# Layer 0 experts moved from the edge-routing loop to a sorted stage of their own behind the gates

## What was changed

The experts leave the loop, which is then `routing_graph`. The normalized rows are stored to HBM untransposed (t_row) instead of transposed (t_hT). `hot` gets two buffers, and `hoth`, the one-hot of the upper part that `wide` is made from, moves from SBUF to a PSUM bank. Behind the gates come `dispatch` with 4 experts (28 units of places in the first half, 27 used in the second) and `routed_experts`, 55 units of 256 rows, where each row appears under its two chosen experts. There the first product is in float32, and the second in three float32r passes of high and low parts; before it was the other way round. `add_experts` goes.

```diff
             def rows(n, k):
                 wait(act, h_turned, n - 3)
+                if t_h is not None:
+                    if isinstance(n, int):
+                        wait(act, h_stored[k % 4], n // 4 * 16)
+                    else:
+                        act.wait_ge(h_stored[k % 4], (n - k) * 4 + k // 4 * 16)
                 nc.scalar.activation(h[k % 4][:, :], X[:, at(n), :], ACT.Identity, bias=nmr[:, at(n)],
                                      scale=rstd[:, at(n)]).then_inc(h_ready, 1)
...
             def store(n, k):
-                if k % 2 == 0:
-                    return
-                if t_hT is not None:
-                    sp.wait_ge(hT_ready, n + 1)
-                    pair = n // 2 if isinstance(n, int) else (n - k) // 2 + k // 2
-                    sp.dma_start(t_hT[at(pair), :, :].rearrange("a p (k c) -> (a p) k c", k=KD),
-                                 hT[k // 2][:, :, :]).then_inc(hT_stored[k // 2], 16)
-                rows(n, k)
+                if t_h is not None:
+                    sp.wait_ge(h_ready, n + 1)
+                    sp.dma_start(t_h[at(n, P), :], h[k % 4][:, :]).then_inc(h_stored[k % 4], 16)
+                if k % 2 == 1:
+                    rows(n, k)
...
-        hot = m.sb("hot", [P, T, L3], F32R)
+        hot = [m.sb(f"hot{s}", [P, T, L3], F32R) for s in range(2)]
...
-        hoth = m.sb("hoth", [P, T, H3])
+        hoth = m.ps("hoth", [P, T, H3])
...
-            def load_raw(i):
-                wait(act, hT_ready, i)
-                act.dma_start(raw[:, :, :].rearrange("p k c -> p (k c)"),
-                              t_hT[at(i), :, :].rearrange("a p c -> (a p) c")).then_inc(raw_in, 16)
-            def mark(n, half):
-                tiles = range(half * TH, half * TH + TH)
-                for t in tiles:
-                    nc.scalar.activation(hot[:, t, :], iota[:, :], ACT.Abs,
+            def mark(n, s):
+                wait(act, summed, (n - 1) * NC)
+                for t in range(T):
+                    nc.scalar.activation(hot[s][:, t, :], iota[:, :], ACT.Abs,
                                          bias=places.lo[:, at(n * T + t)], scale=-1.0).then_inc(apart_ready, 1)
-                act.wait_ge(apart_ready, n * T + (half * TH + TH))
-                of = hot[:, half * TH:half * TH + TH, :]
-                nc.scalar.activation(of, of, ACT.Relu, bias=1.0, scale=-1.0).then_inc(hot_ready, 1)
-            def gelu(i, e):
-                u_ = i * EX0 + e
-                wait(act, y_made, u_ - 1)
-                for k in range(M0):
-                    if k % 2 == 0:
-                        act.wait_ge(hid_made, u_ * M0 + (k + 2))
-                    nc.scalar.activation(hid[e % 2][:, k, :], psH[k // 2][:, k % 2, :], ACT.Gelu,
-                                         bias=b1[:, e, k:k + 1]).then_inc(hid_ready, 1)
-            def group(n, s, i, j):
+                for half in range(2):
+                    act.wait_ge(apart_ready, n * T + (half * 4 + 4))
+                    of = hot[s][:, half * 4:half * 4 + 4, :]
+                    nc.scalar.activation(of, of, ACT.Relu, bias=1.0, scale=-1.0).then_inc(hot_ready, 1)
+            def group(n, s):
...
-            def hidden(i, e):
-                u_ = i * EX0 + e
-                pe.wait_ge(hT_ready, i + 1)
-                for j in range(M0):
-                    if j % 2 == 0:
-                        wait(pe, hid_ready, u_ * M0 + (j - 2))
-                    for k in range(KD):
-                        for a, b in PASSES:
-                            done = nc.tensor.matmul(psH[j // 2][:, j % 2, :], w1[a][:, e, k, j * P:(j + 1) * P],
-                                                    hT[b][:, k, :], start=k == 0 and (a, b) == PASSES[0],
-                                                    stop=k == KD - 1 and (a, b) == PASSES[-1])
-                    done.then_inc(hid_made, 1)
-            def rows_of(i, e):
-                u_ = i * EX0 + e
-                pe.wait_ge(hid_ready, u_ * M0 + M0)
-                wait(pe, y_ready, u_)
-                for q in range(2):
-                    for k in range(M0):
-                        done = nc.tensor.matmul(psY[:, q, :], hid[e % 2][:, k, q * P:(q + 1) * P],
-                                                w2[:, e, k, :], start=(k == 0), stop=(k == M0 - 1))
-                done.then_inc(y_made, 1)
-            def group(n, s, i, j):
+            def group(n, s):
...
-                                    sums[:, b, 0:H3 * SC], hot[:, t, b * P:(b + 1) * P],
+                                    sums[:, b, 0:H3 * SC], hot[s][:, t, b * P:(b + 1) * P],
...
-def add_experts(nc, prefix, X, GT, t_y):
...
-                    for q in range(2):
-                        b = n * 2 + q
-                        if e > 0:
-                            dve.wait_ge(added, n * (2 * EX0) + (2 * e + q - 1))
-                        nc.vector.scalar_tensor_tensor(X[:, at(b), :], y[s][:, e, q, :].unsqueeze(1),
-                                                       GT[:, at(b), e], X[:, at(b), :],
-                                                       ALU.mult, ALU.add).then_inc(added, 1)
...
+def routed_experts(nc, prefix, X, t_row, t_ys, slot, gsel, ids, eid, ident, w1_in, w2, b1, b2):
+    with ExitStack() as stack:
+        m = Mem(nc, stack, prefix)
+        UH = HB + EX0 - 1
+        UNITS = 2 * UH - 1
+        R = 8
+        Y = 4
+        HELD = 3
+        rows = [m.sb(f"rows{r}", [P, 2, D]) for r in range(R)]
+        hT = [m.sb(f"hT{s}", [P, KD, W]) for s in range(2)]
+        full = m.sb("full", [P, M0, W])
+        hid = [[m.sb(f"hid{s}{k}", [P, M0, W], F32R) for k in range(2)] for s in range(2)]
+        held = [m.sb(f"held{k}", [P, KD, F0]) for k in range(HELD)]
+        y = [m.sb(f"y{s}", [P, 2, D]) for s in range(2)]
+        back = [m.sb(f"back{k}", [P, 2, D]) for k in range(Y)]
+        psT = [m.ps(f"psT{s}", [P, KD, W]) for s in range(2)]
+        psH = [m.ps(f"psH{j}", [P, 512]) for j in range(M0)]
+        psY = [m.ps(f"psY{s}", [P, 2, D]) for s in range(2)]
+        block = stack.enter_context(nc.Block())
+        BLOCKS = VB + 1
+        FIRST = UH + R
+        def steps(stages):
+            for u in range(UNITS + 1):
+                for lag, stage in stages:
+                    if 0 <= u - lag < UNITS:
+                        stage(u - lag)
+        def chosen(eng, u):
+            return at(eng.value_load(eid[0:1, u:u + 1], min_val=0, max_val=EX0 - 1))
+        @block.gpsimd
+        def _(pool):
+            def take(u):
+                wait(pool, turned, u - R + 1)
+                for q in range(2):
+                    pool.indirect_dma_start(
+                        out=rows[u % R][:, q, :], out_offset=None, in_=t_row,
+                        in_offset=bass.IndirectOffsetOnAxis(ap=ids[:, 2 * u + q:2 * u + q + 1], axis=0),
+                    ).then_inc(landed[u % R], 16)
+            def take_back(b):
+                if b == 0:
+                    for s in range(2):
+                        pool.wait_ge(y_stored[s], 16 * ((UH + 1 - s) // 2))
+                if b == HB:
+                    for s in range(2):
+                        pool.wait_ge(y_stored[s], 16 * ((UNITS + 1 - s) // 2))
+                wait(pool, added, 2 * (b - Y + 1))
+                for c in range(2):
+                    pool.indirect_dma_start(
+                        out=back[b % Y][:, c, :], out_offset=None, in_=t_ys[b // HB],
+                        in_offset=bass.IndirectOffsetOnAxis(ap=slot[:, b, c:c + 1], axis=0),
+                    ).then_inc(back_in[b % Y], 16)
+            for u in range(UNITS):
+                if u >= FIRST:
+                    take_back(u - FIRST)
+                take(u)
+            for b in range(UNITS - FIRST, BLOCKS):
+                take_back(b)
+        @block.tensor
+        def _(pe):
+            def turn(u):
+                pe.wait_ge(landed[u % R], 32 * (u // R + 1))
+                wait(pe, hT_ready, u - 1)
+                for q in range(2):
+                    for k in range(KD):
+                        last = nc.tensor.transpose(psT[u % 2][:, k, q * P:(q + 1) * P],
+                                                   rows[u % R][:, q, k * P:(k + 1) * P], ident[:, :])
+                last.then_inc(turned, 1)
+            def hidden(u):
+                pe.wait_ge(held_in[u % HELD], 16 * (u // HELD + 1))
+                pe.wait_ge(hT_ready, u + 1)
+                wait(pe, full_ready, u * M0)
+                for j in range(M0):
+                    for k in range(KD):
+                        last = nc.tensor.matmul(psH[j][:, 0:W], held[u % HELD][:, k, j * P:(j + 1) * P],
+                                                hT[u % 2][:, k, :], start=k == 0, stop=k == KD - 1)
+                    last.then_inc(made, 1)
+            def rows_of(u):
+                e = chosen(pe, u)
+                pe.wait_ge(hid_ready, u + 1)
+                wait(pe, y_ready, u - 1)
```

(202 more changed lines are left out.)

21 lines of the change are left out of this document (3 added, 18 removed).

## What the kernel has to compute

```python
# layer 0, x = layernorm of the node rows, [6250, 256]
h = (x @ W_gat).reshape(M, HEADS, NUM_EXPERTS)            # 4 heads, 4 experts
e = leaky_relu(a_src[src] + a_dst[dst], 0.2)              # 131072 edges and loops
alpha = softmax of e over the edges of each dst
agg = segment_sum(h[src] * alpha[:, :, None], dst) + b_gat
scores = _layernorm(agg, ln_gamma, ln_beta).reshape(M, HEADS, NUM_EXPERTS).mean(1)
topk_s, topk_i = top_k(scores, 2); w = softmax(topk_s)
for ei in range(NUM_EXPERTS):
    g = where(topk_i == ei, w, 0.0).sum(-1)
    hh = gelu(x @ W1[ei] + b1[ei])                        # 256 -> 512
    out = out + g[..., None] * (hh @ W2[ei] + b2[ei])     # 512 -> 256
```

## Baseline

| | |
|---|---|
| times | 5105.34 us median (5103.24 to 5106.86) |
| profiled execution | 5106.68 us, span 5104.6 us |
| busy | PE 3719.3 us, VectorE 3073.4, ScalarE 1884.4, GpSimd 3048.6 |
| routing stage `rgraph` | 1335.6 to 3213 us |
| in it, GpSimd gathers (L1435) | 1190.1 us busy, 1162 ns each; 292.1 us of issue gaps, 381.8 us of waits for `rgraph_val` |
| in it, VectorE for the experts (L1470, L1529) | 68.2 + 17.1 us |
| in it, VectorE wait for ScalarE's `part` (L1586) | 61.4 us |
| in it, TensorE picking (L1616) | 295.5 us busy |
| `addex` | VectorE from 3242.4 to 3322.9 us |
| graph loop of layer 0, gathers (L518 `att`) | 944 ns each |
| `disp1` of layer 1 | 4655.8 to 4709.8 us |
| `ex1` of layer 1, 59 units | 4709.8 to the end |

### Profiler output for the unedited kernel

The page is one execution under the profiler, slowest core; times in us unless marked ns, Lnnn a source line. Parts: engine busy times, 40 slices in busy tenths (PEclk is TensorE's granted clock), DMA queues, the critical chain, the costliest instruction groups (busy, mean ns, idle before and its releaser), DMA issues. The chain is left out here.

```text
span 5104.6 us, 78287 instructions
## 1 busy us (share of the span) xinstructions
PE 3719.3 (73%) x23846; PEld 3304.4 (65%) x23846; DVE 3073.4 (60%) x6078; ACT 1884.4 (37%) x3206; POOL 3048.6 (60%) x2945
## 2 busy tenths in 40 slices
PE   3656656564799999999999999155565655644994
PEld 3444444443799999999999999144444444424993
DVE  6777777776577777777777777862222222275234
ACT  2000000002577777777777777120000000013552
POOL 1777777772666666666666666027777777702456
PEclk8888888885799999999999999678888888877997
DMA  3222222222222112221222222523333333301776
GB/s 112 55 56 55 55 55 55 55 55 78 52 42 46 41 42 44 42 44 40 44 44 42 40 46 40 207 88 103 104 105 103 103 103 103 100 26 62 213 224 186
DMA packets 225492, 397.13 MB, mean 78 GB/s; under 512 B 65042, under 2 KB 122620, under 8 KB 221500
## 3 DMA queue, kind: packets, MB, share of 16 engines
q0 software_dynamic: 109696, 205.97, 18.0%
q1 hardware_dynamic: 111916, 180.87, 10.8%
q10 hardware_dynamic: 3600, 6.56, 0.4%
HBM read 321.17 MB, written 72.00 MB: 77 GB/s over the span
## 5 line engine op out<-in xcount | busy, mean ns | idle before, releaser
L1435 POOL DMA_INDIRECT rgraph_rows<-t_src,rgraph_stage x1024 | 1190.1, 1162 | 689.3 <-DVE rgraph_val L1509 381.8
L518 POOL DMA_INDIRECT gin_rows<-t_row,gin_stage x832 | 786.5, 945 | 487.5 <-issue 264.6
L1522 DVE TENSOR_TENSOR rgraph_wide<-rgraph_hoth,rgraph_part 128x680 fp32r<-128x680 f32 x1024 | 831.4, 863 | 375.9 <-PE rgraph_sums L1653 351.6
L1653 PE MATMUL rgraph_sums<-rgraph_wide,rgraph_hot 128*128 128x340 f32 x6144 | 1023.3, 322 | 17.0 <-DVE rgraph_wide L1522 13.4
L1653 PEld LDWEIGHTS rgraph_sums<-rgraph_wide,rgraph_hot 128*128 128x128 f32 x6144 | 957.8, 189 | 29.9 <-issue 20.6
L518 POOL DMA_INDIRECT att_rows<-t_msg,att_stage x832 | 785.4, 944 | 269.0 <-issue 266.3
L658 PE MATMUL att_psW<-att_val,att_hot 128*128 128x260 f32 x1664 | 543.9, 498 | 444.8 <-DVE att_val L584 273.5
L658 PE MATMUL gin_psW<-gin_rows,gin_hot 128*128 128x256 f32 x1664 | 540.4, 496 | 437.7 <-DMA gin_rows<-t_row,gin_stage 263.2
L658 PEld LDWEIGHTS att_psW<-att_val,att_hot 128*128 128x128 f32 x1664 | 414.2, 255 | 574.3 <-issue 485.3
L658 PEld LDWEIGHTS gin_psW<-gin_rows,gin_hot 128*128 128x128 f32 x1664 | 417.4, 257 | 560.7 <-issue 477.7
L1564 ACT ACTIVATE rgraph_hot<-rgraph_iota,rout_lo 128x384 fp32r<-128x384 f32 x1024 | 546.2, 604 | 295.0 <-PE rgraph_sums L1653 281.9
(11 more groups left out here) (327 smaller groups left out, 5017.0 us busy)
## 6 DMA issues: line engine op xcount, KB each, us to landing
rgraph_lob<-t_lo SPq DMA_DIRECT2D x128, 256.0 KB, 3.3
ex_held<-e_w SPq DMA_DIRECT2D x118, 256.0 KB, 3.6
t_y<-rgraph_y SPq DMA_DIRECT2D x100, 256.0 KB, 2.4
addex_y<-t_y SPq DMA_DIRECT2D x25, 1024.0 KB, 5.0
rgraph_rows<-t_src,rgraph_stage POOLq DMA_INDIRECT x1024
t_ys<-ex_y SPq DMA_DIRECT2D x59, 256.0 KB, 4.2
att_rows<-t_msg,att_stage POOLq DMA_INDIRECT x832, 2.5
gin_rows<-t_row,gin_stage POOLq DMA_INDIRECT x832, 2.8
```

Of the source, the lines that this page charges most:

```text
L518: pool.indirect_dma_start(out=rows[s][:, t, :], out_offset=None, in_=table, in_offset=bass.IndirectOffsetOnAxis(ap=stage[s][:, t:t + 1], a ...
L1435: pool.indirect_dma_start(out=rows[s][:, t, :], out_offset=None, in_=table_src, in_offset=bass.IndirectOffsetOnAxis(ap=stage[s][:, t:t + 1 ...
L1522: done = nc.vector.tensor_tensor(wide[c % 2][:, p, :, :, :], hoth[:, tiles, :].unsqueeze(3).to_broadcast([P, TC, H3, SC]), part[:, p, tile ...
L1653: done = nc.tensor.matmul(sums[:, b, 0:H3 * SC], hot[:, t, b * P:(b + 1) * P], wide[c % 2][:, p, t - c * TC, :, :].rearrange("p n c -> p ( ...
```

## Expected

The prediction took TensorE to bound the routing loop before, and a two-buffer TensorE-VectorE ring after. 5105 - 357 (loop) - 85 (addex) + 52 (dispatch) + 461 (experts) = 5176, stated as 5175 us, range 5100 to 5240 us.

## On the chip

New time over old: 1.0796, so slower.

The changed kernel takes 5510.66 us in the median (5506.76 to 5513.14, 4 runs), the kernel before, measured beside it, 5104.29 us (5100.37 to 5106.86, 4 runs): a ratio of 1.0796, 95% interval 1.0777 to 1.0815. The forecast was 5175 us, with 5240 us as its upper end. In the later sections the kernel before took 5103.73 us beside the first four experiments and 5106.53 us beside the last two.

The account below looks back on a forecast made before the run.

Parts of the forecast that it names:

- the forecast 1520 us: Routing loop after the change: about 1520 us, 357 less, at nearly 12 us a group.
- TensorE bounds the loop before: Routing loop before the change: TensorE busy 1869.6 of 1877.4 us at full clock, VectorE's largest wait for its sums.
- the ring of the prediction: Routing loop, second chunk's sums to next group's: wide 1.6, other work 4.4, wide 1.6, two sums 4.0, total 11.7 us.
- The stage that adds the experts goes: After the loop: addex goes, 85 us; dispatch takes 52 us, the new expert stage 461 us, with nothing running beside it.
- the 7.0 us of the sum: New expert stage, TensorE per unit: 16 float32 and 24 float32r instructions plus 4 transposes, 385 us for 55 units.
- The one-hot in PSUM shortens nothing: Routing loop: moving the one-hot to PSUM was expected to shorten nothing on the ring.
- The strongest other side: Routing loop: less VectorE-GpSimd hindrance, gathers from 1162 towards 944 ns, loop 1318 us, kernel 4975 us; chance of faster 0.13.
- The forecast of "slower": Whole kernel: slower, chance 0.80, since the experts filled TensorE in a loop whose other engines set nearly 12 us a group.
- The sum: Whole kernel: 5105 - 357 - 85 + 52 + 461 = 5176 us, stated as 5175.

Follow-up runs that it names:

- the first four experiments: Changed kernel with filler matmuls 5280.5 us, with four wide buffers 5514.31 us, with one-hot in SBUF 5508.24 us; kernel before without layer 0's experts 4989.04 us.
- the last two: Changed kernel with the pick moved ahead of the first chunk's sums, 5197.21 us; the same move with four wide buffers, 5059.64 us.

## Looking back

### Why the prediction was wrong

The main cause: the experts had been nearly free inside the routing loop, and outside it they cost their whole time. When they left the loop, TensorE idled 361 us ahead of the sums, 2.75 us in a typical one of the 128 groups, its granted clock fell from 1.00 to 0.85, and the loop took 1849.6 us instead of the forecast 1520 us. The loop alone takes 1849 us: so it measured in the changed kernel, and so when the experts were simply left out of the kernel before (1849.1 us), which with them in the loop took 1877.4 us. Their matmuls, 662 us by the busy time of their groups, cost the loop 28 us, and leaving them out with the stage that added them saved 114.7 us in all, in one run. As a stage of their own they lie on the path, and the stretch from the last sums to the experts added grew from 110.4 to 525.3 us, by 415 us.

Point by point:

- **TensorE bounds the loop before.** Right, it was busy 1869.6 of 1877.4 us. Taking the experts from the engine that is always busy still gave 28 us: with a full clock the loop without them takes 1621 us, 256 us less, and the fallen clock takes 229 us of that back. The 662 us were too much besides, since groups' busy times overlap: with a full clock, no experts and the pick moved TensorE was busy 1297.8 us, 572 us less than before.
- **The loop falls to 1520 us, by a ring at full clock: VectorE fills two buffers with spread values (`wide`), TensorE sums them, and each waits for the other.** Wrong, and it is the step that failed: 1849.6 us. Two things were missed.
  - *The clock*, the larger part. The prediction took the matmuls' durations from a loop at full clock and left the clock as it was. Without the experts TensorE idles 2.75 us in a group, and the 24 matmuls behind the gap took 5.43 and 6.75 us instead of 3.98. The sums were busy 1249.4 us instead of 1023.3. With 50 useless matmuls a group in the gap the clock went back to 1.00, the sums to 1021.9 us, the loop to 1621 us and the kernel to 5280.5 us. That is 229 us of the loop's miss of 330.
  - *The link*, the smaller part, 101 us. There was a ring of hand-overs, but it went through the pick (TensorE's look-up of the target's term for the next group) and not through the wide buffers. TensorE works in the order of the program, and the pick for the next group stood behind two chunks' sums. From the end of those sums to VectorE's first step on the next group went 2.40 us (2001.84 to 2004.24), from there to `wide` 4.75 us, to the sums 1.69 us, and two chunks' sums take 3.98 us: 12.8 us a group, where the ring of the prediction had 11.7 and nearly 12 with handoffs. Four wide buffers alone changed nothing (5514.31 us). The pick moved to the head of the group gave 5197.21 us with the loop at 1539 us, and with the four buffers too 5059.64 us with the loop at 1405 us. So the buffers are a second ring just behind the first, and the forecast of 1520 us came near that second ring. Of the 101 us the pick's place is 82, by the two loops at a full clock (1621 and 1539 us), and 19 us are the sum of the buffers' ring, which was a little short.
- **The stage that adds the experts goes, 85 us, and dispatch and experts take 52 + 461 us.** Right: dispatch and the stage took 500 us (3231.0 to 3731.4 us) where 513 us were forecast. A unit of 256 rows took TensorE 6.6 us, (3645.6 - 3289.3) / 54, instead of the 7.0 us of the sum. Behind TensorE's last matmul, which ends at 3660.3 us, follow 71 us of gathering back and adding, where 70 us were forecast.
- **The one-hot in PSUM shortens nothing.** Right. Put back in SBUF it gave 5508.24 us against 5510.66. The gathers were 945 ns with the bank and 1142 ns without, in time in which GpSimd waits for VectorE.
- **The strongest other side, a loop at TensorE's own 1318 us because the gathers become shorter.** It didn't come: the gathers did fall to 945 ns, as it supposed, but they don't hold the loop.
- **Not foreseen:** 21 us ahead of the loop. In the projection ScalarE waited 49.7 us, 23 times, for stores of the normalized rows out of the buffers that it writes next. About half of that replaced waits for TensorE, which were 24.0 us there before. The stretch of this work grew from 52.8 to 77.1 us; this wasn't tested by itself.

The forecast of "slower" held, for half of its reason. The sum gave +71 us where +406 us were measured, and 330 us of loop time and 21 us of projection are missing in it, against 13 us too much for the new stage and 5 us in the rest.

### What to carry to other kernels

Work that shares a loop with a ring of hand-overs can be nearly free, however busy its engine looks. Before it is moved out, ask what the engine will do in the time that it filled, draw the loop's ring in program order of each engine (who issues what behind what, not only who has how many buffers), and price the matmuls behind a new gap at the clock that a gap gives, not at the one that the busy loop had. If moving the work out is right all the same, cut the ring first: the same new stage made the kernel 8% slower with the old order, and 0.9% faster with the pick moved and two more buffers. What these two edits give in the kernel before, with the experts still in the loop, was not measured; TensorE was busy 99.6% of that loop.

### What the runs showed of the hardware

- With gaps of 2.75 us in a loop of 14.5 us a group the granted clock was 0.85 in the mean, and 0.70 and 0.54 in two stretches just behind a gap. Filling the gap with matmuls brought it back to 1.00. With gaps of 0.4, of 1.1, and of 0.53 and 1.35 us a group it was 1.00.
- Useless matmuls, busy for 319 us in all, on an engine that otherwise waited, made the kernel 230 us faster.
- The place of one input changed another engine's time: gathers of GpSimd took 945 ns while VectorE read one operand of `wide` from PSUM, and 1142 ns while it read both from SBUF. `wide` itself took 860 and 865 ns.
